# Cross-attention and RWKV layer in float32: projections issued in quarters, and other orders of the engines' programs

### What is the reference?

```python
# layer 0, per batch (channels are the 256 rows, n the 512 columns)
g_x, theta_x, phi_x = conv(g, ctx).T, conv(theta, x).T, conv(phi, ctx)
y = ((theta_x @ phi_x / n) @ g_x).T
x = batchnorm(conv(w, y)) + x
# layer 1, per batch (L = 256 tokens, C = 512 channels, 32 heads of 16)
xa = ln(x); sx = shifted(xa) - xa
m = einsum(tanh((xa + sx * maa_x) @ maa_w1), maa_w2)          # five mixes: w, k, v, r, g
xw, xk, xv, xr, xg = (xa + sx * (maa_j + m_j) for j in "wkvrg")
w = exp(-exp(time_decay + tanh(xw @ decay_w1) @ decay_w2))
r, k, v, g = xr @ Wr.T, xk @ Wk.T, xv @ Wv.T, silu(xg @ Wg.T)
y = scan over tokens: out = r (faaaa * k v + s); s = k v + w * s
x = x + groupnorm(y) * g @ Wo.T
xc = ln(x); sxc = shifted(xc) - xc
rr = sigmoid((xc + sxc * fmaa_r) @ fWr.T)
kk = square(relu((xc + sxc * fmaa_k) @ fWk.T))
x = x + rr * (kk @ fWv.T)
```

### Which lines change?

The half blocks of the projections and of the first layer's phi/g are cut in two, so that a list can place quarters. The waits stand in front of the first quarter of each half, the signal behind the second. The lists of TensorE, VectorE, ScalarE, GpSimd and of the transfers are put in other orders, in fill, iteration and drain.

```diff
-            def columns_half(out, half, w, rhs, signal):
-                for mt in [2 * half, 2 * half + 1]:
-                    for kt in range(CT):
-                        mm = pe.matmul(out[:, mt * L:(mt + 1) * L], w[:, kt, mt * P:(mt + 1) * P], rhs[:, kt, :],
-                                       start=(kt == 0), stop=(kt == CT - 1))
-                mm.then_inc(signal, 1)
-
-            def rows_half(out, t, w, lhs, signal):
+            def columns_tile(out, mt, w, rhs, signal):
                 for kt in range(CT):
+                    mm = pe.matmul(out[:, mt * L:(mt + 1) * L], w[:, kt, mt * P:(mt + 1) * P], rhs[:, kt, :],
+                                   start=(kt == 0), stop=(kt == CT - 1))
+                if mt % 2:
+                    mm.then_inc(signal, 1)
+
+            def rows_part(out, t, part, w, lhs, signal):
+                for kt in [2 * part, 2 * part + 1]:
                     mm = pe.matmul(out[:, t * C:(t + 1) * C], lhs[:, kt, t * P:(t + 1) * P], w[:, kt, :],
                                    start=(kt == 0), stop=(kt == CT - 1))
-                mm.then_inc(signal, 1)
+                if part:
+                    mm.then_inc(signal, 1)
...
-            def a_gate(a, half):
+            def a_gate(a, mt):
                 if a is None:
                     return
-                pe.wait_ge(mix_ready, 10 * a + 10)
-                pe.wait_ge(R_ready, 2 * a + half + 1)
-                if a == 0:
-                    pe.wait_ge(w_sq["Wg"], 16)
-                columns_half(PB, half, sq_w["Wg"], xmix[:, 1], g_mm)
+                if mt % 2 == 0:
+                    pe.wait_ge(mix_ready, 10 * a + 10)
+                    pe.wait_ge(R_ready, 2 * a + mt // 2 + 1)
+                    if a == 0:
+                        pe.wait_ge(w_sq["Wg"], 16)
+                columns_tile(PB, mt, sq_w["Wg"], xmix[:, 1], g_mm)
...
```

The beginning of TensorE's iteration, where most blocks change places:

```diff
                 b_reads(b3, 0)
                 a_gate(b2, 0)
+                c_value(b4, 0, 0)
                 a_turn(b1)
                 a_gate(b2, 1)
                 b_reads(b3, 1)
-                c_value(b4, 0)
-                c_value(b4, 1)
-                b_chunks(b2, 0, 2)
+                c_value(b4, 0, 1)
+                a_gate(b2, 2)
+                a_gate(b2, 3)
+                c_value(b4, 1, 0)
+                c_value(b4, 1, 1)
                 c_turn_y(b3, 0)
-                b_chunks(b2, 2, 3)
+                b_chunks(b2, 0, 1)
+                c_turn_y(b3, 1)
+                b_chunks(b2, 1, 3)
                 a_ranks(b1)
-                c_turn_y(b3, 1)
                 b_chunks(b2, 3, 4)
+                c_wo(b3, 0, 0)
                 a_mix(b1, 0)
-                b_chunks(b2, 4, 5)
-                c_wo(b3, 0)
-                b_chunks(b2, 5, 6)
+                c_wo(b3, 0, 1)
+                b_chunks(b2, 4, 6)
+                c_wo(b3, 1, 0)
+                b_chunks(b2, 6, 7)
                 a_decay(b1)
-                b_chunks(b2, 6, 8)
                 a_mix(b1, 1)
+                c_wo(b3, 1, 1)
                 a_decay2(b1)
-                c_wo(b3, 1)
-                b_chunks(b2, 8, 9)
+                b_chunks(b2, 7, 8)
                 a_mix(b1, 2)
+                b_chunks(b2, 8, 9)
...
```

GpSimd's iteration, and the beginning of ScalarE's fill:

```diff
             def iteration(i):
                 b2, b3, b4 = (batch(i, n) for n in [2, 3, 4])
+                b_chunks(b4, 12, 14)
                 a_mix(b3, 2)
-                b_chunks(b4, 16, 17)
-                b_chunks(b4, 12, 16)
+                b_chunks(b3, 0, 1)
+                b_chunks(b4, 14, 16)
                 a_mix(b3, 3)
                 a_mix(b3, 4)
                 a_rstd(b2)
-                b_chunks(b3, 1, 4)
+                b_chunks(b3, 1, 5)
                 a_mix(b2, 0)
-                b_chunks(b3, 4, 8)
+                c_rstd(b4, 0)
+                b_chunks(b3, 5, 7)
                 a_mix(b2, 1)
-                b_chunks(b3, 8, 9)
-                c_rstd(b4, 0)
                 c_rstd(b4, 1)
-                b_chunks(b3, 9, 12)
-                b_chunks(b3, 0, 1)
+                b_chunks(b3, 7, 11)
+                b_chunks(b4, 16, 17)
+                b_chunks(b3, 11, 12)
...
                 a_att(0)
                 a_theta(0)
                 setup(0)
-                a_xa(0)
                 a_att(1)
                 a_theta(1)
+                a_xa(0)
                 a_ranks(0)
```

More of the change, by code:

```diff
@@ L356, in drain @@
                 store(6)
+                keep_x1(7)
                 bring_x1(7)
@@ L371, in keep_warm, with a_phi_g @@
                     pe.matmul(bank[:, 0:L], dec[:, 0:P], dec[:], start=True, stop=True)
-            def a_phi_g(s):
+            def a_phi_g(s, half):
                 if s is None:
@@ L376, in a_phi_g @@
                 out, c_in = layer1(s)[0], ctx_a if ahead(s) else ctx_t
-                if ahead(s):
+                if half:
+                    pass
+                elif ahead(s):
                     pe.wait_ge(ctx_ahead, 16 * (AHEAD.index(s) + 1))
@@ L389, in a_phi_g @@
                         pe.wait_ge(w_pg, 16)
-                for m in range(CT):
+                for m in [2 * half, 2 * half + 1]:
                     for kt in range(TT):
@@ L393, in a_phi_g @@
                                        start=(kt == 0), stop=(kt == TT - 1))
-                mm.then_inc(pg_mm, 1)
+                if half:
+                    mm.then_inc(pg_mm, 1)
             def a_att(s):
@@ L538, in a_value @@
+            def a_value(a, mt):
                 if a is None:
                     return
[L540 to L546, removed]
+                if mt % 2 == 0:
+                    pe.wait_ge(mix_ready, 10 * a + 6)
+                    pe.wait_ge(K_ready, 2 * a + mt // 2 + 1)
+                    if a == 0:
+                        pe.wait_ge(wv_centred, 1)
+                columns_tile(PB, mt, sq_w["Wv"], xmix[:, 2], v_mm)
@@ L547, in a_receptance @@
+            def a_receptance(a, mt):
                 if a is None:
                     return
[L549 to L553, removed]
-            def a_gate(a, half):
+                if mt % 2 == 0:
+                    pe.wait_ge(mix_ready, 10 * a + 8)
+                    pe.wait_ge(vT_ready, 2 * a + mt // 2 + 1)
+                    if a == 0:
+                        pe.wait_ge(w_sq["Wr"], 16)
+                columns_tile(PB, mt, sq_w["Wr"], xmix[:, 0], r_mm)
@@ L659, in c_turn_y, with c_wo @@
                 turn_rows_half(y, t, PC, y_turned)
-            def c_wo(c, t):
+            def c_wo(c, t, part):
                 if c is None:
                     return
[L664 to L670, removed]
+                if part == 0:
+                    if c == B - 1 and t == 0:
+                        pe.wait_ge(gate_ready, 2 * B)
+                        keep_warm(PB, 7)
+                    pe.wait_ge(yg_ready, TT * c + t + 1)
+                    if c == 0:
+                        pe.wait_ge(wo_half, 1)
+                for kt in [2 * part, 2 * part + 1]:
                     mm = pe.matmul(PC[:, t * C:(t + 1) * C], y[:, t * C + kt * P:t * C + (kt + 1) * P], sq_w["Wo"][:, kt, :],
                                    start=(kt == 0), stop=(kt == CT - 1))
-                mm.then_inc(wo_mm, 1)
+                if part:
+                    mm.then_inc(wo_mm, 1)
             def c_turn(c, t):
@@ L682, in c_turn, with c_key, c_receptance, c_value @@
                 turn_rows_half(sqb, t, PC, z2_turned)
-            def c_key(c, half):
+            def c_key(c, mt):
                 if c is None:
                     return
[L687 to L695, removed]
+                if mt % 2 == 0:
+                    if c == B - 1 and mt == 0:
+                        pe.wait_ge(gate_ready, 2 * B)
+                        keep_warm(PB, 11)
+                    pe.wait_ge(xk2_ready, c + 1)
+                    if c == 0:
+                        pe.wait_ge(w_sq["fWk"], 16)
+                columns_tile(PC, mt, sq_w["fWk"], cols(sqb[:]), fk_mm)
+            def c_receptance(c, t, part):
                 if c is None:
                     return
[L698 to L704, removed]
+                if part == 0:
+                    pe.wait_ge(xr2_ready, c + 1)
+                    pe.wait_ge(relu_ready, 2 * c + t + 1)
+                    if c == 0:
+                        pe.wait_ge(w_sq["fWr"], 16)
+                rows_part(PC, t, part, sq_w["fWr"], sxc, fr_mm)
+            def c_value(c, t, part):
                 if c is None:
                     return
[L707 to L711, removed]
+                if part == 0:
+                    pe.wait_ge(kk_ready, 2 * (c + 1))
+                    pe.wait_ge(sig_ready, TT * c + t + 1)
+                    if c == 0:
+                        pe.wait_ge(w_sq["fWv"], 16)
+                rows_part(PC, t, part, sq_w["fWv"], cols(kk[:]), fv_mm)
             def setup(s):
@@ L728, in fill @@
                 a_x1(0)
-                a_phi_g(1)
+                a_phi_g(1, 0)
```

(167 more changed lines are left out.)

241 lines of the change are left out of this document (124 added, 117 removed).

### Where does the old version spend its time?

The page is one execution under the profiler, slowest core; times in us unless marked ns, Lnnn a source line. Parts: engine busy times, 40 slices in busy tenths (PEclk is TensorE's granted clock), DMA queues, the critical chain, the costliest instruction groups (busy, mean ns, idle before and its releaser), DMA issues.

```text
span 919.9 us, 16352 instructions
## 1 busy us (share of the span) xinstructions
PE 870.7 (95%) x6490; PEld 585.2 (64%) x6490; DVE 639.5 (70%) x1110; ACT 352.8 (38%) x715; POOL 294.9 (32%) x281
## 2 busy tenths in 40 slices
PE   7699999799999999999998999999999999999997
PEld 5477568457764686557764676646865577457674
DVE  3357966898479836997379954898468965986341
ACT  1222145523553146423363243531464236316422
POOL 3033641374107520373105720175202730640000
PEclk9799999899999999999999999999999999999999
DMA  8820102000010001100021000200001000000010
GB/s 309 307 69 0 47 20 75 1 1 1 2 69 24 1 2 60 56 1 1 2 70 47 1 1 2 93 23 1 2 24 46 1 1 2 24 24 2 1 46 23
DMA packets 17020, 34.09 MB, mean 37 GB/s; under 512 B 2224, under 2 KB 3888, under 8 KB 16944
## 3 DMA queue, kind: packets, MB, share of 16 engines
q1 hardware_dynamic: 14048, 31.20, 9.5%
q10 hardware_dynamic: 2896, 1.84, 0.6%
HBM read 24.65 MB, written 8.39 MB: 36 GB/s over the span
## 4 chain that ended last, share of the span: by engine, by line
PE 65%; DVE 17%; issue 5%; POOL 5%; ACT 4%; DMA 2%; SPq 1%; DVEq 0%; POOLq 0%; ACTq 0%
PE PB L496 21%; PE PC L502 8%; PE CH L578 6%; PE PC L496 6%; POOL prod L1953 3%; PE CH L637 3%; PE CH L614 3%; PE PC L671 3%; PE PA L489 3%; DVE av L1550 2%; PE PB L371 2%; DVE RA L1520 2%; DMA sq_Wo<-in_square 2%; DVE xmix L1458 2%; DVE wprod L1505 2%
## 5 line engine op out<-in xcount | busy, mean ns | idle before, releaser
L1943 POOL TENSOR_TENSOR xmix<-xmix,xa 128x512 f32<-128x512 f32 x80 | 96.5, 1227 | 190.9 <-DVE xmix L1458 190.9
L578 PE MATMUL CH<-prod,ones 128*128 128x512 f32 x272 | 143.3, 627 | 14.6 <-DVE prod L1482 5.2
L1953 POOL TENSOR_TENSOR prod<-RA,K 128x512 f32<-128x512 f32 x112 | 132.3, 1196 | 68.2 <-DVE RA L1520 41.0
L1458 DVE SCALAR_TENSOR_TENSOR xmix<-PA,chan,sx 128x256 f32<-128x256 f32 x160 | 66.1, 475 | 47.9 <-PE PA L489 47.9
L578 PEld LDWEIGHTS CH<-prod,ones 128*128 128x128 f32 x272 | 47.2, 194 | 64.9 <-issue 35.9
L1550 DVE TENSOR_TENSOR av<-CH,vT 128x512 f32<-128x512 f32 x112 | 76.2, 681 | 14.2 <-PE CH L578 14.0
L1132 ACT ACTIVATE st<-av,half 32x512 f32<-32x512 f32 x64 | 74.6, 1166 | 20.9 <-DVE av L1595 19.5
L1556 DVE TENSOR_REDUCE yred<-av 128x64 f32<-128x512 f32 (+2 forms) x112 | 76.9, 686 | 3.9
L496 PE MATMUL PC<-sqb,sq_fWk 128*128 128x256 f32 x256 | 58.6, 383 | 2.4 <-DVE sqb L1674 2.4
L496 PE MATMUL PB<-xmix,sq_Wg 128*128 128x256 f32 x256 | 58.5, 382 | 0.0
L496 PE MATMUL PB<-xmix,sq_Wr 128*128 128x256 f32 x256 | 58.5, 383 | 0.0
(11 more groups left out here) (162 smaller groups left out, 1407.2 us busy)
## 6 DMA issues: line engine op xcount, KB each, us to landing
x<-x_rows SPq DMA_DIRECT2D x11, 512.0 KB, 3.3
x<-in_x SPq DMA_DIRECT2D x8, 512.0 KB, 3.9
x_rows<-x SPq DMA_DIRECT2D x8, 512.0 KB, 3.4
out_x<-x SPq DMA_DIRECT2D x8, 512.0 KB, 2.7
ctx_t<-in_ctx SPq DMA_DIRECT2D x5, 512.0 KB, 4.9
y<-in_ctx SPq DMA_DIRECT2D x3, 512.0 KB, 8.1
sq_Wk<-in_square SPq DMA_DIRECT2D x1, 1024.0 KB, 13.1
sq_Wv<-in_square SPq DMA_DIRECT2D x1, 1024.0 KB, 16.4
```

What stands on the lines that cost most here:

```text
L578: pe.matmul(CH[:, (g % 2) * CHUNK:(g % 2 + 1) * CHUNK], ones16[:], prod[:, g % 3, :], start=True, stop=True).then_inc(chunk_mm, 1)
L1458: i = dve.scalar_tensor_tensor(xmix[:, SLOT_OF[name], ct, :], PA[:, ct * L:(ct + 1) * L], vec("maa_" + name, ct), sx[:, ct, :], ALU.add, A ...
L1943: pool.tensor_tensor(m, m, xa[:, ct:ct + 2, 1:L + 1], ALU.add).then_inc(mix_ready, 1)
L1953: pool.tensor_tensor(by_pair(prod[:, g % 3, :], h), r, k, ALU.mult).then_inc(prod_pool, 1)
```

### What were the times without the change?

| | |
|---|---|
| time, median of 3 | 921.98 us |
| profiled execution, its own time | 921.95 us |
| its span | 919.9 us |
| TensorE matmul busy | 870.7 us (95%) |
| VectorE busy | 639.5 us (70%) |
| ScalarE busy | 352.8 us (38%) |
| GpSimd busy | 294.9 us (32%) |
| TensorE on the chain that ended last | 65% of the span |
| VectorE / GpSimd / ScalarE on that chain | 17% / 5% / 4% |

### Faster or slower?

Faster: a run takes 1.7% less time than it did.

The change makes the kernel faster: 905.54 us (median of 4 runs, 905.25 to 905.75) against 921.42 us measured beside it, a ratio of 0.9828 with a 95% interval of 0.9811 to 0.9845, or some 16 us.

The account below looks back on a forecast made before the run. TensorE was taken to bound the kernel. Five iterations win 6 us, and about 1 us won in the fill stands against about 1 us lost in the drain: 921.98 - 6 = 916 us, range 906 to 924.

Parts of the forecast that it names:

- The change has little to win there: Steady stretch: TensorE is busy 106.72 of 110 us and waits 3.28; no multiplication or weight load is added.
- the 1.2 us counted: Steady iteration: short gaps before chunks, mix and decay ranks partly close, 1.2 of 3.28 us, five times, 6 us.
- The 5.2 us wait at the first chunk: Placed in the fill: one of its largest gaps, said to hang on R, whose order stays the same.
- The drain loses 1 us because the last batch is serial: Drain: about 1 us lost, as the last batch is serial there.
- The mix, and chunk 2 behind both y transposes: Iteration: half of the Wo block hides the mix's 0.55 us; chunk 2 follows about 0.5 us more work.
- GpSimd's waits stay in part: Iteration: TensorE's waits for GpSimd partly remain, since its chain of products is as long as before.
- The fill gains about 1 us: Fill: 1 us won of 16.15 us of waits in its first 120 us.
- The 6.8 us wait at the attention multiplication: Fill, second stage: this gap can shrink, as ScalarE takes batch 1's attention copy before the transposed batch 0.
- The strongest way to the other side: Iteration: second y transpose, some 5 us earlier, comes 1.5 us late each time; no gap closes; about 929 us; slower 0.20.

### Why was the prediction right in direction and wrong in size?

The forecast was 916 us with a range of 906 to 924; the kernel takes 905.54 us, 15.9 us below the time measured beside it where 6 were forecast. **Main cause:** TensorE, which sets the pace, loses less time where one block hands over to the next. Projection quarters now stand where only whole halves could stand before, and cover the copies and norms of the other engines; in the steady state this takes the period from 107.43 to 105.27 us. With the quarters joined back to halves at the first one's place, on all lists of the new kernel, the period is 107.60 us and the time 933.36 us. The five iterations bring 11.06 us of the 16.7 us of span, the drain 4.14, the fill 1.50. The sum had 6 us for the iterations, 1 us lost in the drain and 1 us gained in the fill: the first two terms failed, by some 5 us each.

- *"The change has little to win there", since TensorE waits only 3.28 us in 110 us.* This step failed: the visible waits were taken for all that could be won. Of 2.16 us per period only 0.97 came out of them (3.26 to 2.29 us), close to the 1.2 us counted. Another 1.2 us came out of busy time, in the third to fifth iteration alike: the same chunk sums took 15.52 instead of 16.48 us per period, the y transposes 0.87 instead of 1.26. A busy row of TensorE is not work alone. Its modelled end runs over part of a wait: a block whose row says 0.59 us, wait or no wait, lets the next one start after 0.44 us where nothing is waited for. The blocks beside the 7 waits of a period took 2.0 us more than at their fastest, those beside the 3 waits that are left 0.75 us. Over the whole kernel busy time fell by 9.4 us with the same 6490 instructions. Of the 5.06 us that the iterations brought beyond the 6 counted, the third to fifth brought 2.9 and the first 2.8; the second fell 0.6 short. The Trainium skill, Perfetto Trace Analysis, section "Identifying the Most-Contended Engine", says that matmul busy share is no good measure of how near TensorE is to its limit, and its section "Summary: the profiler window per engine type" calls the reported end of a matmul estimated; this trace agrees, with 95% busy both before and after.
- *The 5.2 us wait at the first chunk lies in the fill and hangs on R, whose order is the same.* Wrong place and wrong cause. It stands at 171.59 us, in the first iteration, in front of batch 1's first chunk, which waits for VectorE behind the group norm of batch 0's second state read. The row that it was taken from gives no time. That read moved ahead of the last gate quarters, the wait fell from 5.24 to 2.73 us, and the first iteration gained 3.98 us where 1.2 were counted. With that read moved in the kernel before, in halves, and the gate blocks of ScalarE and VectorE put behind the norm, the wait fell to 3.22 us and the time to 918.31 us.
- *The low clock was left out of the sum.* Around the end of the 5.24 us wait, from 170 to 175 us, the granted clock was 0.52, and the four chunk instructions behind it took 3.78 instead of 1.88 us; in the drain four took 3.48 us. Both low stretches are gone in the profiled run after: some 3.5 us (3.78 - 1.88 and 3.48 - 1.88) of the 9.4 us of busy time. Less of it is time won. The old drain without its low stretch, in the kernel with the one read moved, was 1.04 us shorter; and two kernels that differ from the one after by some joined quarters, and in which the clock did fall in the first iteration, needed 93.53 and 93.85 us for it against 93.55. The Trainium skill, TensorE: Matmul & The Clock Gate, section "What's actually happening", says that the throttled state is the default and activity releases it; the rows of this case agree so far as each of these falls stands in or just behind a wait of TensorE.
- *The drain loses 1 us because the last batch is serial.* It gained 4.14 us: blocks of batches 5, 6 and 7 still lie between one another in it, and its list matters. Its visible waits fell by 2.5 us (8.24 to 5.73) and its busy time by 1.5, about what the four slow instructions had lost. With the old drain behind the new iterations the kernel takes 930.82 us. Which changes of place brought the 2.5 us stays open.
- *The mix, and chunk 2 behind both y transposes.* Right: the mix's 0.55 us wait went, chunk 2's fell from 0.75 to 0.21 us. *GpSimd's waits stay in part*: right in sum (6.3 us over the kernel before, 6.6 after), but they moved; the decay ranks no longer wait, and two later chunks wait 0.75 us for GpSimd and 1.33 us for VectorE.
- *The fill gains about 1 us.* Right as far as it can be told: 1.50 us between the two profiled runs. Two kernels with the very same fill lists as the one after were 1.3 and 1.4 us shorter than it in this stage. The 6.8 us wait at the attention multiplication fell to 1.5 us, and a new one of 3.4 us came in between the two phi/g halves of batch 0.
- *The strongest way to the other side, a second y transpose that comes too early for its norm,* did not happen: it stands 6 us nearer to the iteration's first chunk (0.86 us behind its start instead of 6.82) and does not wait.

Which cuts matter was not what I had argued either. Joined alone, the quarters of Wo and the keys, between the chunks, cost 0.24 us per period; those of gate and feed-forward value 0.99; those of value and both receptances 1.15, of which 0.76 us stand where a quarter no longer covers the copy of `wa`.

Open stays why the second iteration gained only 0.61 us: in the kernel after TensorE waits 1.34 us within that iteration's state sums, with no releaser in the profile. Open, too, is whether halves with lists made for them on all engines would come near 905 us; both kernels with the quarters joined kept lists made for quarters.

### What carries over to other kernels?

In a pipeline of fixed lists the orders of all engines are one object: with TensorE's iteration list alone put back, the kernel took 1011.82 us, slower than either whole. Count what a finer cut can win from the hand-overs (start to start of the same block, against the best such block) and not from the idle column alone. Look up where a single large wait stands before putting it into the sum, and see whether the clock falls behind it.

### What did the runs show of the hardware that was not expected?

A TensorE wait costs more than its row says. Where a joined receptance left 0.61 us of idle, the next block came 0.76 us later than the block that waits for nothing in the same place. A wait of 5.00 us in the drain was followed by blocks of 2.08 us that take 1.13 us at full clock.

The same wait does not always bring the same clock. Behind the 2.73 us wait of the first iteration four chunk instructions took 1.88 us in the kernel after, and 3.58 us in the kernel with the quarters of gate and feed-forward value joined; the granted clock from 170 to 175 us was 1.00 and 0.76. A wait of 1.47 us in the old drain was followed by 3.48 us for four such instructions, one of 1.48 us in the same drain, in the kernel before with the one state read moved, by 1.88 us. So how long a wait was does not tell alone whether the clock falls.
